# Gate exponentials stored with the rows, softmax's normalisation moved behind the gather

**Profiler page.** How to read it: one execution, slowest core, us unless ns; L and a number is a source line. 1 busy time by engine, 2 the same in 40 slices (tenths; PEclk the granted TensorE clock), 3 DMA queues, 4 the chain that set the end, 5 groups by cost and what they waited for, 6 DMA issues and landing times. The chain is left out here.

```text
span 531.6 us, 11275 instructions
## 1 busy us (share of the span) xinstructions
PE 495.3 (93%) x3530; PEld 474.5 (89%) x3532; DVE 311.3 (59%) x845; ACT 284.9 (54%) x709; POOL 260.8 (49%) x307
## 2 busy tenths in 40 slices
PE   5987876999999999999999999999999999999990
PEld 4876754799999999999999999999999999999990
DVE  7568888475646664566466646654566546553340
ACT  3699992354645455455555554554465456444330
POOL 8456662722554364535454455345634554453232
PEclk9999975999999999999999999999999999999997
DMA  6866542361552346234524452444244332231221
GB/s 165 297 204 188 177 154 56 79 210 22 132 128 37 64 114 136 46 60 102 133 45 97 74 123 50 105 74 112 56 109 93 83 63 35 44 54 15 31 29 14
DMA packets 46219, 50.65 MB, mean 95 GB/s; under 512 B 10600, under 2 KB 41928, under 8 KB 46176
## 3 DMA queue, kind: packets, MB, share of 16 engines
q0 software_dynamic: 14944, 18.33, 21.2%
q1 hardware_dynamic: 29872, 31.32, 19.1%
q10 hardware_dynamic: 1360, 0.53, 0.4%
HBM read 32.41 MB, written 17.73 MB: 94 GB/s over the span
## 5 line engine op out<-in xcount | busy, mean ns | idle before, releaser
L542 POOL DMA_INDIRECT out_dram<-y_out,unit_token x72 | 123.4, 1714 | 192.0 <-DMA out_dram<-y_out,unit_token 96.5
L676 ACT ACTIVATE h_f<-bank,b1T 128x384 f32<-128x384 f32 (+1 forms) x192 | 105.5, 554 | 109.6 <-PE bank L1315 103.8
L1332 PE MATMUL bank<-w_hi,h_hi 128*128 128x256 f32 (+1 forms) x576 | 164.0, 285 | 0.1
L1334 PE MATMUL bank<-w_hi,h_lo 128*128 128x256 f32 (+1 forms) x576 | 162.2, 282 | 0.0
L1333 PE MATMUL bank<-w_lo,h_hi 128*128 128x256 f32 (+1 forms) x576 | 162.0, 281 | 0.0
L1052 DVE CAST h_hi<-h_f 128x384 fp32r<-128x384 f32 (+1 forms) x192 | 69.3, 361 | 157.2 <-ACT h_f L676 154.7
L1311 PE MATMUL bank<-in_hi,w_hi 128*128 128x384 f32 (+1 forms) x384 | 125.6, 327 | 0.1
L1312 PE MATMUL bank<-in_hi,w_lo 128*128 128x384 f32 (+1 forms) x384 | 125.1, 326 | 0.0
L1315 PE MATMUL bank<-in_lo,w_hi 128*128 128x384 f32 (+1 forms) x384 | 125.1, 326 | 0.0
L1332 PEld LDWEIGHTS bank<-w_hi,h_hi 128*128 128x128 f32 (+1 forms) x576 | 104.6, 182 | 0.8 <-DVE h_lo L1057 0.3
L1333 PEld LDWEIGHTS bank<-w_lo,h_hi 128*128 128x128 f32 (+1 forms) x576 | 104.6, 182 | 0.7
(11 more groups left out here) (165 smaller groups left out, 534.8 us busy)
## 6 DMA issues: line engine op xcount, KB each, us to landing
w_raw<-in_L_ffn_W_dram SPq DMA_DIRECT2D x16, 1024.0 KB, 5.7
out_dram<-x SPq DMA_DIRECT2D x16, 256.0 KB
rows_scratch<-x SPq DMA_DIRECT2D x16, 256.0 KB
x_sb<-in_x_dram SPq DMA_DIRECT2D x15, 256.0 KB, 3.1
out_dram<-y_out,unit_token POOLq DMA_INDIRECT x72, 4.0
b_wide<-in_L_ffn_b_dram SPq DMA_DIRECT2D x8, 128.0 KB, 3.0
gathered<-rows_scratch,unit_token POOLq DMA_INDIRECT x63, 2.9
wq_sb<-in_L_xattn_Wq_dram ACTq DMA_DIRECT2D x1, 256.0 KB, 4.0
```

What stands on the lines that cost most here:

```text
L542: pool.indirect_dma_start(out[:, :], bass.IndirectOffsetOnAxis(ap=unit_token[0:n_rows, u, j:j + 1], axis=0), y_out[0:n_rows, j, :], None, ...
L676: act.activation(h_f32[:, chunk % 3, 0:N], ps_up[chunk % 3][:, 0:N], ACT.Gelu, bias=cols(b1T, HC * e + c, 1)).then_inc(gelu_made, 1)
L1332: pe.matmul(to, hi, w2_hi[par][:, c, :], start=(c == 0), stop=False)
L1334: ins = pe.matmul(to, lo, w2_hi[par][:, c, :], start=False, stop=(c == HC - 1))
```

**Starting point.**

| | before |
|---|---|
| median of 3 runs | 533.4 us (532.59 to 533.64) |
| profiled execution, its own time | 533.39 us |
| its span | 531.6 us |
| TensorE busy | 495.3 us (93%) |
| VectorE busy | 311.3 us (59%), 845 instructions |
| ScalarE busy | 284.9 us (54%), 709 instructions |
| GpSimd busy | 260.8 us (49%) |
| mean granted TensorE clock | 0.974 |

**Computes.**

```
x = x + cross_attention(layernorm(x), ctx)
xf = layernorm(x).reshape(T, D)                 # T = 4096, D = 256
gates = softmax(xf @ Wg.T, axis=-1)             # E = 8
topw, topi = top_k(gates, 2)
C = int(round(2 * T * 1.05 / E))
buf[e, pos] = xf[token]                          # pos: rank of the token in its expert, dropped from C on
h = gelu(buf @ W1[e] + b1[e])                   # H = 1024
y = h @ W2[e] + b2[e]
out[token] = topw[token, 0] * y[first choice] + topw[token, 1] * y[second choice]
x = x + out
```

**Change tried.** ScalarE writes the exponentials into the gate columns of the rows in `x1`, and these are stored as soon as they are made. The sum over the 8 exponentials and its inverse are made on VectorE for each gathered unit of three tiles, and the copy of the gate column becomes a product with the inverse. The fill of the gate columns in unused rows becomes 1, so that their sum isn't zero.

```diff
--- before.py
+++ after.py
@@ -175,11 +175,6 @@
         gmax = tmp("gmax", [P, 2, 4])
         gsub = tmp("gsub", [P, TILES, E])
         glog = tmp("glog", [P, TILES, E])
-        gexp = tmp("gexp", [P, TILES, E])
-        gsum = tmp("gsum", [P, 2, 4])
-        ginv = tmp("ginv", [P, 2, 4])
-        gsum_two = tmp("gsum_two", [P, 8])
-        ginv_two = tmp("ginv_two", [P, 8])
 
         best = tmp("best", [P, CHUNKS, CH])
         same = tmp("same", [P, TILES, E])
@@ -201,6 +196,8 @@
 
 
         gate_of = sb("gate_of", [P, 3, UT])
+        exp_sum = sb("exp_sum", [P, UT])
+        exp_inv = sb("exp_inv", [P, UT])
         w1_hi.append(sb("w1_hi1", [P, KD, H], F32R))
         w1_lo.append(sb("w1_lo1", [P, KD, H], F32R))
         w2_hi.append(sb("w2_hi1", [P, HC, D], F32R))
@@ -242,14 +239,12 @@
         glog_made = sem("glog_made")
         x1_stored = [sem(f"x1_stored{i}") for i in range(X1)]
         rows_stored = [sem(f"rows_stored{i}") for i in range(X1 // 2)]
-        gmax_made, gsub_made, gexp_made, gsum_made, ginv_made, rows_gated = (
-            sem("gmax_made"), sem("gsub_made"), sem("gexp_made"), sem("gsum_made"), sem("ginv_made"),
-            sem("rows_gated"))
+        gmax_made, gsub_made, gexp_made = sem("gmax_made"), sem("gsub_made"), sem("gexp_made")
 
 
         route = sem("route")
         mean_col_made = sem("mean_col_made")
-        gathered_zeroed = sem("gathered_zeroed")
+        gathered_filled = sem("gathered_filled")
         same_choice_made = sem("same_choice_made")
         counts_made, counts_copied, place_made = sem("counts_made"), sem("counts_copied"), sem("place_made")
         iota_scaled = sem("iota_scaled")
@@ -264,6 +259,7 @@
         rows_in = [sem(f"rows_in{i}") for i in range(3)]
         first_in = [sem(f"first_in{i}") for i in range(UT)]
         gelu_loaded = sem("gelu_loaded")
+        exp_summed, exp_inverted = sem("exp_summed"), sem("exp_inverted")
         unit_token_made, gate_copied = sem("unit_token_made"), sem("gate_copied")
         rows_normed = sem("rows_normed")
         turned, in_hi_made, in_lo_made = sem("turned"), sem("in_hi_made"), sem("in_lo_made")
@@ -355,7 +351,7 @@
 
             def store_rows(batch):
 
-                sp.wait_ge(rows_gated, batch)
+                sp.wait_ge(gexp_made, batch)
                 sp.wait_ge(shift2_made, 2 * batch)
                 first = 2 * (batch - 1) % X1
                 sp.dma_start(rows_batches[batch - 1][:, :, D:RW], x1[:, first:first + 2, :, D:RW].rearrange("p n t d -> p (n t) d")).then_inc(rows_stored[first // 2], 16)
@@ -511,7 +507,7 @@
                 pool.wait_ge(rows_stored[ring], 16 * (PAIRS // X1 + 1))
             for ring in range(X1):
                 pool.wait_ge(x1_stored[ring], 16 * (2 * (PAIRS // X1) + 1))
-            pool.wait_ge(gathered_zeroed, 1)
+            pool.wait_ge(gathered_filled, 1)
             pool.wait_ge(slots_ready, 1)
             for u in range(3):
                 for j in range(UT):
@@ -585,8 +581,8 @@
             def gate_exp(batch):
 
                 act.wait_ge(glog_made, batch)
-                cut = slice(4 * (batch - 1), 4 * batch)
-                act.activation(gexp[:, cut], glog[:, cut], ACT.Exp).then_inc(gexp_made, 1)
+                first, cut = 2 * (batch - 1) % X1, slice(4 * (batch - 1), 4 * batch)
+                act.activation(x1[:, first:first + 2, :, D:ROW], glog[:, cut].rearrange("p (n t) e -> p n t e", t=2), ACT.Exp).then_inc(gexp_made, 1)
 
             def step1(s):
                 if due(s, 3):
@@ -740,7 +736,9 @@
                 dve.sem_inc(begun, UT)
 
 
-            dve.memset(zeros[:], 0.0).then_inc(zeroed, 1)
+            dve.memset(zeros[:, 0:D], 0.0)
+            dve.memset(zeros[:, D:ROW], 1.0)
+            dve.memset(zeros[:, ROW:RW], 0.0).then_inc(zeroed, 1)
             dve.memset(ones[:], 1.0).then_inc(zeroed, 1)
 
             dve.memset(ctx_sb[:, :, CD:2 * P], 0.0).then_inc(padded, 1)
@@ -749,7 +747,7 @@
             dve.memset(wgT[:, :, E:EW], -float(D) ** -1.5).then_inc(padded, 1)
             dve.memset(x1[:, :, :, XW + 1:RW], 0.0)
             dve.memset(zeros_bf[:], 0.0).then_inc(zeroed, 1)
-            dve.memset(gathered[:], 0.0).then_inc(gathered_zeroed, 1)
+            dve.memset(gathered[:], 1.0).then_inc(gathered_filled, 1)
 
             dve.wait_ge(prep_pe, 1)
             dve.tensor_copy(ctxT[:], bank[0][:].rearrange("p (n i) -> p n i", n=2)).then_inc(ctxT_copied, 1)
@@ -894,24 +892,6 @@
                 r, cut = batch % 2, slice(4 * (batch - 1), 4 * batch)
                 dve.wait_ge(gmax_made, batch)
                 dve.tensor_tensor(gsub[:, cut], logits, gmax[:, r].rearrange("p (t o) -> p t o", o=1).to_broadcast([P, 4, E]), ALU.subtract).then_inc(gsub_made, 1)
-
-            def gate_sum(batch):
-
-                dve.wait_ge(gexp_made, batch)
-                dve.tensor_reduce(gsum[:, batch % 2], gexp[:, 4 * (batch - 1):4 * batch], AX.X, ALU.add).then_inc(gsum_made, 1)
-
-            def gate_inverse(batch):
-
-                dve.wait_ge(gsum_made, batch)
-                dve.reciprocal(ginv[:, batch % 2], gsum[:, batch % 2]).then_inc(ginv_made, 1)
-
-            def gate_rows(batch):
-
-                first = 2 * (batch - 1) % X1
-                dve.wait_ge(ginv_made, batch)
-                dve.wait_ge(glog_made, batch)
-                inv = ginv[:, batch % 2].rearrange("p (t o) -> p t o", o=1).to_broadcast([P, 4, E])
-                dve.tensor_tensor(x1[:, first:first + 2, :, D:ROW].rearrange("p n t e -> p (n t) e"), gexp[:, 4 * (batch - 1):4 * batch], inv, ALU.mult).then_inc(rows_gated, 1)
 
             def gate_logits(batch):
                 first = 2 * (batch - 1) % X1
@@ -952,17 +932,13 @@
                     p = s - 2
                     dve.wait_ge(scores_read, p + 1)
                     dve.tensor_reduce(nmax[:, p % 2], score[:, p % 2], AX.X, ALU.max, negate=True).then_inc(score_scaled, 1)
-                batch, gated = batch_due(s, 0), batch_due(s, 2)
+                batch = batch_due(s, 0)
                 if batch is not None:
 
                     dve.wait_ge(x1_made, 2 * batch)
                     gate_max(batch, gate_logits(batch))
-                if gated is not None:
-                    gate_sum(gated)
                 if batch is not None:
                     gate_sub(batch, gate_logits(batch))
-                if gated is not None:
-                    gate_inverse(gated)
                 if s == 0:
                     key_biases()
                     value_weights()
@@ -980,8 +956,6 @@
                     choose_first(chunk, chunk + 1)
                     choose_second(chunk, chunk + 1)
                     routed.append(n)
-                if gated is not None:
-                    gate_rows(gated)
                 if routing_due(s, 2) is not None:
                     chunk = routing_due(s, 2)
                     slots(chunk, chunk + 1)
@@ -1005,15 +979,6 @@
 
             one_hots(chunk, 1)
 
-            first, cut = 2 * (last - 2) % X1, slice(4 * (last - 2), 4 * last)
-            dve.wait_ge(gexp_made, last)
-            dve.tensor_reduce(gsum_two[:], gexp[:, cut], AX.X, ALU.add).then_inc(gsum_made, 2)
-            dve.wait_ge(gsum_made, last)
-            dve.reciprocal(ginv_two[:], gsum_two[:]).then_inc(ginv_made, 2)
-            dve.wait_ge(ginv_made, last)
-            inv = ginv_two[:].rearrange("p (t o) -> p t o", o=1).to_broadcast([P, 8, E])
-            dve.tensor_tensor(x1[:, first:first + 4, :, D:ROW].rearrange("p n t e -> p (n t) e"), gexp[:, cut], inv, ALU.mult).then_inc(rows_gated, 2)
-
             def w1_low(e, par, b):
                 w1h, w1l, raw = (a[:].rearrange("p k (b h) -> p (k b) h", b=2) for a in (w1_hi[par], w1_lo[par], w1_raw))
                 dve.wait_ge(w1_hi_made, 4 * e + b + 1)
@@ -1043,8 +1008,12 @@
                     dve.tensor_tensor(in_lo[u % 2][:, k, 0:N], ps_turn[k][:, 0:N], in_hi[u % 2][:, k, 0:N].bitcast(F32), ALU.subtract).then_inc(in_lo_made, 1)
 
                 gate = gathered[:, ring, :, D + e:D + e + 1] if isinstance(e, int) else gathered[:, ring, :, bass.ds(D + e, 1)]
+                dve.tensor_reduce(exp_sum[:], gathered[:, ring, :, D:ROW], AX.X, ALU.add).then_inc(exp_summed, 1)
+                dve.wait_ge(exp_summed, unit + 1)
+                dve.reciprocal(exp_inv[:], exp_sum[:]).then_inc(exp_inverted, 1)
+                dve.wait_ge(exp_inverted, unit + 1)
                 dve.wait_ge(y_ready, upto(UT * (unit - 2) + 1))
-                dve.tensor_copy(gate_of[:, ring], gate.rearrange("p j o -> p (j o)")).then_inc(gate_copied, 1)
+                dve.tensor_tensor(gate_of[:, ring], gate.rearrange("p j o -> p (j o)"), exp_inv[:], ALU.mult).then_inc(gate_copied, 1)
 
             def hidden_high(it, u, c):
                 unit, N, chunk = BODY * it + u, unit_cols(u), HC * u + c
```

**Effect.** The edit hardly moved the run time (+0.28%).

| | before | after |
|---|---|---|
| median of 20 runs | 533.25 us (532.59 to 534.71) | 534.94 us (533.16 to 536.4) |
| ratio of times | | 1.0028, 95% interval 1.0018 to 1.0038 |
| profiled execution, its own time | 533.39 us | 534.53 us |
| its span | 531.6 us | 532.8 us |
| TensorE busy | 495.3 us | 496.1 us |

The change makes the kernel slower, by 0.28% or 1.5 us; the forecast was 1.8 us faster.

A forecast was written before the change was run, and what follows sets the result against it. TensorE was taken to bound the expert loop, and a short chain through the gate stores and first gather the stretch before it. Sum: 533.4 - 1.4 (early store) - 0.4 (attention part) = 531.6 us, range 530.2 to 533.2 us.

The forecast's parts named there:

- The step that failed: Expert part: reduction, reciprocal and two waits per unit, roughly 0.4 us, 10 us in all on VectorE, counted as 0.
- The other side: Expert part: added operations delay GELU buffers, TensorE idles 0.15 us per unit, 3.6 us over 24: 535.2 us; slower 0.07.
- The early store: Before the expert loop: last stores issued some 5 us earlier, first gather 1.8 us earlier, of which 1.4 us counts.
- The attention part: Six batches each lose three VectorE operations, 3 us in all; only the last batch's half microsecond counts: 0.4 us.

The follow-up runs named there:

- the tiles last: Changed kernel with the two tiles exp_sum and exp_inv allocated last, so all others lie as in the kernel before: 534.96 us against 532.89, ratio 1.0041.

**Why the prediction was wrong.**

**The main cause.** The change put a sum, an inverse and a product on VectorE in every one of the 24 units of the expert part, 0.45 us more than the copy that stood there, and these cost about 3.6 us of the kernel's time. With the early store kept and the three operations left out, the kernel ran in 530.39 us against 532.8 before (ratio 0.9961); with them it has a ratio of 1.0028, and the difference is 0.67% or 3.6 us (2.7 to 4.4 by the two intervals). A second way gives the same: the kernel before with the operations added has 1.0038, with nothing added but their two tiles, unused, 0.9964, a difference of 0.74% or 3.9 us.

**The step that failed: "VectorE has 175 us free, and the products it feeds are consumed a unit later, so I count 0."** The free time is an average. VectorE's work comes in bursts, and the operations were put in front of one: behind them in the same queue stand the GELU's high and low halves, the split of the next weights and the bias sum. The chain can be followed in the first pass, that is the first turn of the loop over six units. The bias sum adds b2 to a finished output tile; ScalarE scales what it gives by the gate. VectorE and ScalarE in the changed kernel:

```profile
129.32 0.17 DVE L1016 TENSOR_TENSOR gate_of<-gathered,exp_inv 128x3 f32<-128x3 f32 x1
129.43 0.36 DVE L1021 CAST h_hi<-h_f 128x384 fp32r<-128x384 f32 x1
129.70 0.55 DVE L1026 TENSOR_TENSOR h_lo<-h_f,h_hi 128x384 fp32r<-128x384 f32 x1
130.17 0.68 DVE L985 TENSOR_TENSOR w_lo<-w_raw,w_hi 128x512 fp32r<-128x512 f32 x1
130.77 0.55 DVE L1026 TENSOR_TENSOR h_lo<-h_f,h_hi 128x384 fp32r<-128x384 f32 x1
131.24 0.41 DVE L1035 TENSOR_TENSOR y_sum<-bank,b_wide 128x256 f32<-128x256 f32 x1
...
131.79 0.51 ACT L690 ACTIVATE y_out<-y_sum,gate_of 128x256 f32<-128x256 f32 x1 [2.73 <-DVE y_sum L1035]
...
136.73 0.59 ACT L656 ACTIVATE gathered<-gathered 128x256 f32<-128x256 f32 x1
...
137.46 0.87 PE L1265 MATMUL bank<-ident,gathered 128*128 128x128 f32 x6 [0.22 <-ACT gathered L656]
```

and the same places in the kernel before:

```profile
132.07 0.41 DVE L1066 TENSOR_TENSOR y_sum<-bank,b_wide 128x256 f32<-128x256 f32 x1
...
132.60 0.51 ACT L694 ACTIVATE y_out<-y_sum,gate_of 128x256 f32<-128x256 f32 x1 [2.11 <-DVE y_sum L1066]
...
137.62 0.59 ACT L660 ACTIVATE gathered<-gathered 128x256 f32<-128x256 f32 x1
```

At the transposes before this stretch TensorE was 1.38 us ahead of the kernel before. VectorE's bias sum is only 0.83 us ahead, so it is 0.55 us late; ScalarE, which takes its work in order, hands the delay on to its output scaling (0.57 us late) and to the last normalisation (0.49 us late), and TensorE, whose slack was smaller, stands still for 0.22 us. The full cost of this place shows against the kernel with the early store and without the operations, which has the same addresses. Its transposes of units 2 and 3:

```profile
119.86 1.14 PE L1261 MATMUL bank<-ident,gathered 128*128 128x128 f32 x6
...
136.86 0.82 PE L1261 MATMUL bank<-ident,gathered 128*128 128x128 f32 x6
```

and those of the changed kernel:

```profile
120.08 1.14 PE L1265 MATMUL bank<-ident,gathered 128*128 128x128 f32 x6
...
137.46 0.87 PE L1265 MATMUL bank<-ident,gathered 128*128 128x128 f32 x6 [0.22 <-ACT gathered L656]
```

One unit takes 17.00 us there and 17.38 us here; up to the last of the six transposes it is 0.43 us more. Between the transposes the two traces keep step within 0.03 us: all that TensorE loses, it loses at transposes, except in the last units.

Four times in the run GELU waits for `h_lo` as well, 0.5 to 0.6 us each. Neither wait total is a measure of the loss. ScalarE's for the bias sum is 77.6 us without the operations and 77.5 us with them and the tiles last. TensorE's is 4.2 us in the changed kernel and 1.7 us without the operations, 2.5 of the 3.6 us.

**Where it cost most.** With the operations put off at the loop's edges and in the third last step alone, the kernel's ratio was 1.0006; with them put off everywhere else, 0.9986. Against 1.0028 that is 1.2 us for 5 units at the edges and 2.2 us for the 18 others (unit 0 keeps its place in both). Unit by unit, the traces say where the 2.2 us stand. Against the kernel with the early store and without the operations, the changed kernel is slower by 0.43 us up to the transposes of units 3, 9 and 15, by 0.26 us up to those of 6, 12 and 18, and by 0.16 us up to those of 21: 2.2 us at seven places. Elsewhere away from the edges the difference is at most 0.01 us. The kernel with the operations put off at the edges alone has the same seven losses to within 0.03 us, and the one with them put off everywhere else has none of them. All seven follow a step in which, by the code, VectorE also splits the next expert's first weight matrix. So for the operations of 11 of the 18 units the count of 0 was right. No run puts the operations off in all steps at once. At the loop's jump all of ScalarE's last work in a pass waits for VectorE's last bias sum, and after it ScalarE starts no work for 2.3 to 2.9 us; TensorE's wait there was 1.25 and 1.50 us in the changed kernel, 0.90 and 0.40 us before. Part of the 1.50 is the jump itself, which varied from profile to profile, also without the operations (1.33 us in the kernel before with only the two unused tiles). In the last units TensorE waits 0.57 us for the last `h_lo`.

**The other side was named.** The sentence that the operations stand in front of the hidden layer's splitting and cost TensorE 0.15 us per unit, 3.6 us in all, named the right cause and the right size. Being slower was given a chance of 0.07. Part of the agreement is luck. The loss is not spread over 24 units but stands behind seven of them and at the edges, TensorE mostly waited for ScalarE's normalised rows and not for the GELU buffers, and the 535.2 us that followed lies near the measured 534.94 only because a gain of 1.9 us that the prediction did not have (below) stood in for the forecast gain of 1.8 us, of which little came.

**The early store: right mechanism, half the size.** The prediction had the first gather waiting for the stores and counted 1.4 us from storing earlier. From the finished table to the first expert matmul the kernel before took 9.89 us, the changed one 9.24: 0.65 us; the four other kernels with the early store lie between 9.20 and 9.35, the two others without it at 10.00. The gather did start 1.08 us sooner after the table, but the third one, which ends the chain, now runs while VectorE splits weights and takes 1.48 instead of 0.94 us. The Trainium skill says on the page "SBUF — State Buffer", in "Who interferes with whom", that a VectorE instruction with two SBUF inputs contends with a GpSimd instruction that reads SBUF; the trace agrees in its direction, with this 0.54 us, if issuing a gather is such a GpSimd instruction, which no run here shows. By times the store is worth 0.2 us (the kernel with the early store and the copied gate is 0.03% under the one with only the two unused tiles) or 0.5 us (the changed kernel is 0.10% under the kernel before with the operations added); the intervals are wider than both, so times neither confirm nor exclude the 0.65 us.

**The attention part: forecast 0.4 us, nothing shown.** The prediction let only the last batch's half microsecond of removed VectorE work count. The token table was ready at 91.43 to 92.07 us in the five kernels without the old gate operations and at 91.62 to 92.23 us in the three with them. The two ranges overlap, so a gain of 0.4 us is neither shown nor excluded. ScalarE, which the prediction took for the tighter engine there, was busy 19.41 of 20 us before.

**What the prediction did not have: the room.** The two new tiles of 12 bytes per partition each shift every tile allocated behind them by 64 bytes. The kernel before with only these two tiles, unused, took 530.88 us against 532.89, ratio 0.9964: 1.9 us faster. So the account is 533.25 - 1.9 (room) - 0.3 (early store) + 3.7 (operations) = 534.8 us, against 534.94 measured. The terms come from the same ratios as the total, so that the sum closes is no proof of them. The change was not one effect of 1.5 us, but a loss more than twice as large, half hidden by a gain that has nothing to do with its idea.

**What to carry to other kernels.**

Free time of an engine is read where the new work is put: ask what stands behind it in the same queue, and follow that to the bound engine before counting an addition as 0. Work that was outside a loop and is done once per unit inside it should land in a gap of its engine, not ahead of a burst: moved to the start of the next step, where VectorE waits, the same operations cost nothing at the places where they had cost 2.2 us. When a change allocates tiles, time the kernel before with the bare allocation as well; otherwise the addresses' effect is booked on the idea.

**What the runs showed of the hardware that was not expected.**

Two unused tiles that move all tiles behind them (the odd experts' weights, split inputs and hidden layers) by 64 bytes per partition changed the pace of matmuls with unchanged instructions: two of the six units of a pass together took 33.88 instead of 34.29 us, and the whole kernel 0.36% less. The granted clock was 1.00 in that stretch in both. The Trainium skill says on the page "SBUF — State Buffer", in "Who interferes with whom", that TensorE never waits for another engine there; no rule of that section speaks of an operand's address, and by this measurement it matters. Which of the shifted tiles does it, and whether another engine's access has a part in it, stays open.
